# Batch sums of a two-layer graph network: whole 8 KB blocks in four slots, the squares shared between TensorE, ScalarE and VectorE

## The chip, the cores and the metric

The kernel runs on one core of a Trainium2 chip. A core has TensorE (PE; its weight loads are shown apart as PEld), VectorE (DVE), ScalarE (ACT), GpSimd (POOL) and SyncE (SP), and 16 DMA engines that all queues share. The metric is device time of one execution, in microseconds (us); lower is better. Times quoted for the kernel before are three runs and one profiled execution.

## The reference, cut to what matters

```python
# x: 100000 x 64, 25000 edges (src, dst)
h = relu(layernorm(x))
x = x + mlp4(concat(segsum(w*h[src], dst), segsum(w*h[dst], src), h))
h = relu(layernorm(x))
for layer in (1, 2):
    z   = concat([h[dst], h[src], edge_attr])
    m   = sigmoid(z @ Wf + bf) * softplus(z @ Ws + bs)
    agg = segment_sum(m, dst, 100000)             # 100000 x 64
    mu, var = mean(agg, axis=0), var(agg, axis=0) # over all nodes
    h   = relu((agg - mu) * rsqrt(var + 1e-5) * gamma + beta + h)
out = x + h
```

What the change touches is `mean` and `var` of `agg` over 100000 nodes, one 64-wide sum of squares for each of the two layers. (The plain sum of `agg` comes from the messages and isn't touched.)

## The kernel before, in words

The program is written engine by engine, with semaphores between the engines; the order on each engine is the order in which its block is written. Its stages, one after the other: a message stage (POOL gathers and scatters), a multi-layer perceptron over 25 batches of nodes, then for each of the two layers `i` an edge loop of 50 groups of 500 edges and a **pass** over the whole aggregate table, and at the end a last stage that writes the output.

- **Edge loop** (PE from L1287, DVE from L809, ACT from L1079, POOL from L558). POOL gathers rows of 64 floats by index, 8 gathers for a group (`gather`, L432), two groups ahead, and scatters 4 times for a group (L438). Each scatter waits for the one before. The indices of a gather are made by ACT: `copy(g_idx[:, n], ...)` for the groups 0 and 1 of a layer stands at the head of the layer's turn (L1084 and L1085). ACT also runs the activations of the loop.
- **Pass** (`agg_block` on SP, L356; `d_block` on PE, L1347). The table lies as 125 partitions of 800 node columns of 64 floats. SP reads it in 25 blocks of 32 columns (8 KB in each partition, 1.024 MB a block), every block as two halves of 4 KB in each partition. A half is two DMAs (`halves`, L267): partitions 0 to 111, and 112 to 124. There are two block buffers, so four halves, and a half is read again into its place when PE has counted up `d_used` for it. PE multiplies each pair of columns by itself (128x128, one matmul with the same tile as weights and as moving data) and adds all up in `psum[0]`; the diagonal holds the sums of squares. An fp32 matmul shows in the trace as two MATMUL and two LDWEIGHTS records, so a block of 16 matmuls has 32 of each.
- **After the pass** (L878 to L900): DVE takes the diagonal (L881, tile `bn_x`), PE sums over partitions (L1360), and DVE makes scale and offset of the layer in some 20 small instructions (`bn_s`, `bn_done`). In layer 2, DVE scales the gathered rows with the first layer's result (L827, `c_xc`), which also frees the buffers that POOL's gathers of group 2 fill.
- While the first pass runs, POOL may already gather groups 0 and 1 of layer 2, as soon as ACT has made their indices and all scatters have landed.
- **Last stage** (from L904): loads of 8 KB in each partition from three tables, and a store, for each of 25 blocks; DVE is busy nearly all the time.

`halves` sets how every one of these transfers is cut, and `by_pairs` (L116) writes a loop over block pairs with a hardware counter.

Of the kernel before, what the change touches and what calls it, by code (L numbers as in the profile page):

```python
# [25 lines left out]
ALU = mybir.AluOpType  # L26
ACT = mybir.ActivationFunctionType
AX = mybir.AxisListType
# [34 lines left out]
def past(n, k):  # L63

    return not isinstance(n, int) or n >= k
# [74 lines left out]
def gnn_kernel(nc, x, src, dst, attr, ew, mlp, conv, out, y_tab, x1_tab, agg_tab):  # L140
    ctx = ExitStack()
    with ctx:
# [78 lines left out]
        for name in ("l_x1", "l_keep", "l_a1", "l_a2", "l_xc", "l_sq"):  # L221
# [38 lines left out]
            c_v c_vals c_sidx c_scattered dve_back d_in00 d_in01 d_in10 d_in11 loads_conv d_used  # L260
# [22 lines left out]
        D_PER = (32 * (NB - NB // 2), 32 * (NB // 2))  # L283
# [3 lines left out]
        def _(sp):  # L287
# [64 lines left out]
            for i in range(2):  # L352

                sp.wait_ge(S["c_scattered"], 16 * ECOL * (i + 1))

                def agg_block(m, b, i=i):  # L356
                    n = i * NB + m
                    for h in range(2):

                        if i or past(m, 2):  # L360
                            sp.wait_ge(S["d_used"], 2 * (n - 2) + h + 1)
                        halves(sp, blk[b][:, h * HB:(h + 1) * HB], agg_v[i][:, bass.ds(m * BLK * D + h * HB, HB)],
                               S[f"d_in{b}{h}"])

                by_pairs(sp, NB, agg_block)
# [274 lines left out]
        def _(dve):  # L640
# [168 lines left out]
            for i in range(2):  # L809
# [67 lines left out]

                dve.wait_ge(S["loads_conv"], 16 * N_LOADS_CONV)  # L878
                step.begin(0)
                dve.wait_ge(S["d_used"], 2 * NB * (i + 1))  # L880
# [266 lines left out]


# [32 lines left out]
        def _(pe):  # L1181
# [105 lines left out]
            for i in range(2):  # L1287
# [59 lines left out]
                def d_block(m, b, i=i):  # L1347
                    for j in range(BLK // 2):
                        if j % (BLK // 4) == 0:
                            pe.wait_ge(S[f"d_in{b}{j * 4 // BLK}"], i * D_PER[b] + (m - b) * 16 + 32)  # L1350
                        pair_ = blk[b][0:P, j * 128:(j + 1) * 128]
                        last = t_.matmul(psum[0][:, 0:128], pair_, pair_, start=not past(m, 1) and j == 0,  # L1352
                                         stop=isinstance(m, int) and m == NB - 1 and j == BLK // 2 - 1)
                        if j % (BLK // 4) == BLK // 4 - 1:
                            last.then_inc(S["d_used"], 1)

                by_pairs(pe, NB, d_block)
                pe.wait_ge(S["bn_ready"], 2 * (i + 1))
                for h in range(2):
                    last = t_.matmul(psum[1][0:P, h * 128:(h + 1) * 128], ones[:, 0:P], bn_x[:, h], start=True,  # L1360
                                     stop=True)
# [48 lines left out]
```

## Time and profile before

| | us |
|---|---|
| runs | 5832.06, 5848.29, 5863.72 |
| median of the runs | 5848.29 |
| span of the profiled execution | 5836.0 |
| first pass, first load issued to DVE's L881 | 3916.35 to 4032.12 |
| second pass, the same | 5139.99 to 5246.02 |

The page of the profile gives the span alone for the profiled execution, from its first to its last instruction; it is 12.3 us below the median of the three runs, and inside their spread of 31.7 us. All times within the execution are counted from the span's start. Granted clock is TensorE's: 1.00 is 2.4 GHz and 0.50 is 1.2 GHz. DMA share is the mean busy share of the 16 DMA engines, and GB/s what they moved.

### The profile page before, as it was taken

How to read it: one execution, taken by the hardware profiler on the slowest of the kernel's cores; microseconds unless marked ns; L12 is line 12 of the kernel's file. 1: busy time of each engine (PE TensorE's matmuls, PEld its weight loads, DVE VectorE, ACT ScalarE, POOL GpSimd, SP SyncE). 2: the span in 40 equal slices, each digit the busy share in tenths (PEclk: the TensorE clock that was granted, in tenths of full speed). 3: DMA queues.
4: the chain of work that ended last, by engine and by line, in shares of the span. 5: the costliest groups of instructions: out<-in, count | busy, mean ns of one | idle time of the engine just before them, and what ended most of it. 6: DMA issues, size and time to landing. Idle time of an engine off the chain costs nothing. (4 is left out here: it accounts for less than half of the span.)

```text
span 5836.0 us, 57393 instructions
## 1 busy us (share of the span) xinstructions
PE 3144.8 (54%) x14308; PEld 2230.4 (38%) x14308; DVE 2661.5 (46%) x5653; ACT 1572.9 (27%) x3101; POOL 3969.9 (68%) x3511
## 2 busy tenths in 40 slices
PE   3334333333358889897444444438444444366767
PEld 2222222222236776676333333327333333262222
DVE  4333433433346676674444344311222222208998
ACT  0111111111035565564333233211222222202222
POOL 5888888888754454452788888852888888605664
PEclk9555555555578898897555555558555555587878
DMA  6111111111133333332111111126111111176665
GB/s 207 17 17 17 17 17 17 17 17 17 15 89 132 107 121 127 112 115 85 26 18 18 18 18 18 18 44 150 19 19 19 19 19 19 15 177 184 189 174 154
DMA packets 448032, 379.61 MB, mean 65 GB/s; under 512 B 391019, under 2 KB 391519, under 8 KB 426003
## 3 DMA queue, kind: packets, MB, share of 16 engines
q1 hardware_dynamic: 55390, 310.44, 17.5%
q0 software_dynamic: 390400, 67.21, 11.5%
q8 instruction: 64, 1.05, 0.1%
q14 instruction: 90, 0.74, 0.0%
q10 hardware_dynamic: 2088, 0.17, 0.0%
HBM read 218.54 MB, written 156.03 MB: 64 GB/s over the span
## 5 line engine op out<-in xcount | busy, mean ns | idle before, releaser
L1189 PE MATMUL bank<-ident,e_key 125*125 125x125 f32 x1600 | 443.3, 438 | 1294.1 <-DVE same L834 757.7
L438 POOL DMA_INDIRECT agg_tab<-v_buf,s_idx x400 | 805.1, 2013 | 213.5 <-issue 129.3
L438 POOL DMA_INDIRECT y_tab<-v_buf,s_idx x400 | 804.5, 2011 | 156.0 <-issue 108.5
L1189 PEld LDWEIGHTS bank<-ident,e_key 125*125 125x125 f32 x1600 | 368.5, 325 | 1341.4 <-DVE same L834 775.9
L432 POOL DMA_INDIRECT e_buf<-agg_tab,g_idx x400 | 489.9, 1225 | 223.3 <-issue 219.7
L432 POOL DMA_INDIRECT e_buf<-in_x,g_idx x400 | 508.6, 1272 | 171.7 <-issue 121.3
L432 POOL DMA_INDIRECT e_buf<-x_tab,g_idx x400 | 505.7, 1264 | 134.9 <-issue 111.5
L1274 PE MATMUL bank<-w_blk,area 128*125 128x128 f32 x3200 | 505.9, 306 | 0.0
L988 ACT ACTIVATE g_idx<-end_i 125x8 int32 (+1 forms) x150 | 30.9, 208 | 1653.6 <-DMA e_buf<-agg_tab,g_idx 631.0
L1274 PEld LDWEIGHTS bank<-w_blk,area 128*125 128x125 f32 x3200 | 423.8, 206 | 102.0 <-issue 102.0
L485 POOL TENSOR_SCALAR m_stat<-m_stat 125x32 f32<-125x32 f32 (+3 forms) x408 | 93.9, 230 | 525.2 <-DVE m_stat L756 463.2
L1221 PE MATMUL bank<-w_cen,s_t 128*125 128x64 f32 x800 | 205.3, 406 | 452.0 <-ACT s_t L988 452.0
L1221 PEld LDWEIGHTS bank<-w_cen,s_t 128*125 128x125 f32 x800 | 170.2, 300 | 562.0 <-ACT s_t L988 497.2
L726 DVE TENSOR_TENSOR s_idx<-r_tmp,e_key 125x8 int32<-125x8 f32 x50 | 8.4, 167 | 759.6 <-DMA y_tab<-v_buf,s_idx 759.5
L756 DVE TENSOR_REDUCE m_stat<-area 125x8 f32<-125x512 f32 x400 | 272.0, 680 | 180.5 <-ACT area L1065 174.5
L610 POOL TENSOR_TENSOR area<-area,bn_s 125x2048 f32<-125x2048 f32 x50 | 249.7, 5014 | 123.1 <-DMA area<-agg_tab 123.1
L1243 PE MATMUL bank<-ident,area 125*128 125x125 f32 x1600 | 248.2, 298 | 114.9 <-DVE area L771 111.9
L1073 ACT ACTIVATE area<-bank,shift,gain 128x500 f32<-128x500 f32 x400 | 283.7, 766 | 63.2 <-PE bank L1243 60.3
L1313 PE MATMUL bank<-ident,e_buf 125*128 125x125 f32 x400 | 109.6, 429 | 309.5 <-DVE e_buf L845 225.0
L1352 PE MATMUL bank<-blk 125*128 125x128 f32 x1600 | 201.9, 284 | 118.4 <-DMA blk<-agg_tab 115.5
L1321 PEld LDWEIGHTS bank<-w_fs,zt 128*125 128x125 f32 x800 | 177.2, 325 | 218.4 <-ACT zt L1111 141.6
L821 DVE TENSOR_REDUCE tiny<-e_buf 125x8 f32<-125x512 f32 x50 | 34.3, 686 | 492.4 <-DMA e_buf<-x_tab,g_idx 492.4
(171 smaller groups left out, 7401.7 us busy)
## 6 DMA issues: line engine op xcount, KB each, us to landing
agg_tab<-zeros SPq DMA_DIRECT2D x52, 992.0 KB, 11.6
blk<-agg_tab SPq DMA_DIRECT2D x100, 448.0 KB
area<-agg_tab SPq DMA_DIRECT2D x50, 896.0 KB
y_tab<-zeros SPq DMA_DIRECT2D x26, 992.0 KB, 20.8
area<-y_tab SPq DMA_DIRECT2D x25, 896.0 KB
x_tab<-area SPq DMA_DIRECT2D x25, 896.0 KB
area<-x_tab SPq DMA_DIRECT2D x25, 896.0 KB
out<-blk SPq DMA_DIRECT2D x25, 896.0 KB
```

Of the source, the lines that this page charges most:

```text
L432: g.indirect_dma_start(out=rows[:, b, k, e, :], out_offset=None, in_=tab[0:N, :], in_offset=bass.IndirectOffsetOnAxis(ap=g_idx[:, b, e, k: ...
L438: g.indirect_dma_start(out=tab[:, :], out_offset=bass.IndirectOffsetOnAxis(ap=s_idx[:, b, e, k:k + 1], axis=0), in_=vals[:, b, k, e, :], i ...
L610: g.tensor_tensor(out=cols(part[b][0:P]), in0=cols(part[b][0:P]), in1=bn_s[:, i, 0, :].unsqueeze(1).to_broadcast([P, BLK, D]), op=ALU.mult ...
L756: v.tensor_reduce(out=m_stat[:, u, 1, q * GC:(q + 1) * GC], in_=cols(z_sq[u][0:P, q * W:(q + 1) * W]), axis=AX.X, op=ALU.add).then_inc(S[f ...
L1073: a.activation(h_t[u][:, q * W:q * W + Q * P], psum[4 * u + q][:, 0:Q * P], ACT.Tanh, bias=shift[:, l:l + 1], scale=gain[:, l:l + 1]).then ...
L1189: return t_.matmul(bank[0:P, at_c:at_c + P], e_key[:, b, e, k:k + 1].to_broadcast([P, P]), idp, start=True, stop=True)
L1221: last = t_.matmul(psum[4 + k % 2][0:P, e * D:(e + 1) * D], s_t[:, k % 2, e * P:(e + 1) * P], w_cen[:, 0, :], start=True, stop=True)
L1243: last = t_.transpose(bank[:, a * P:(a + 1) * P], source[0:P, q * W + a * 128:q * W + (a + 1) * 128], idp)
L1274: last = t_.matmul(bank[q][0:P, a * 128:(a + 1) * 128], h_t[u][:, q * W + a * P:q * W + (a + 1) * P], w_blk[:, l, :], start=False, stop=(a ...
L1313: last = t_.transpose(psum[2][:, k * P:(k + 1) * P], hw[:, b, k].rearrange("p e d -> p (e d)"), idp)
L1321: last = t_.matmul(psum[4 + b][0:P, k * 128:(k + 1) * 128], zt[:, k * P:(k + 1) * P], w_fs[:, i, :], start=False, stop=(k == GT - 1))
L1352: last = t_.matmul(psum[0][:, 0:128], pair_, pair_, start=not past(m, 1) and j == 0, stop=isinstance(m, int) and m == NB - 1 and j == BLK ...
```

## The change

The pass reads whole blocks of 8 KB in each partition into four places (the two block buffers, the upper half of `e_buf`, and `v_buf`). TensorE multiplies only the first 20 of the 32 columns (10 matmuls a block). ScalarE squares the other 12 columns (768 floats in each partition) into one of two buffers, and VectorE adds them to a running sum; after the last block VectorE reduces that sum to 64 values, and one more small matmul adds it to the sum over partitions. A place is read again when both PE (`d_used`) and ACT (`d_sq`) have gone through it. The loops over blocks are written out.

```diff
-        D_PER = (32 * (NB - NB // 2), 32 * (NB // 2))
+        d_slot = [blk[0], blk[1], e_buf[:, 2:4, :].rearrange("p a w -> p (a w)"),
+                  v_buf[:, :, :].rearrange("p a w -> p (a w)")]
...
+        D_PE = 20
+        d_squares = [e_buf[0:P, 1, 0:(BLK - D_PE) * D],
+                     same[:, :, :, :].rearrange("p a b w -> p (a b w)")[:, 0:(BLK - D_PE) * D]]
+        d_sum = dve_e[:, :, :, :].rearrange("p a k d -> p (a k d)")
@@ sync
-                def agg_block(m, b, i=i):
+                for m in range(NB):
                     n = i * NB + m
-                    for h in range(2):
-                        if i or past(m, 2):
-                            sp.wait_ge(S["d_used"], 2 * (n - 2) + h + 1)
-                        halves(sp, blk[b][:, h * HB:(h + 1) * HB], agg_v[i][:, bass.ds(m * BLK * D + h * HB, HB)],
-                               S[f"d_in{b}{h}"])
-                by_pairs(sp, NB, agg_block)
+                    if m >= 4:
+                        sp.wait_ge(S["d_used"], n - 3)
+                        sp.wait_ge(S["d_sq"], n - 3)
+                    halves(sp, d_slot[m % 4], agg_v[i][:, m * BLK * D:(m + 1) * BLK * D], S[f"d_in{m % 4}"])
@@ vector, after the edge loop of layer i
+                for m in range(NB):
+                    n = i * NB + m
+                    dve.wait_ge(S["d_sq"], n + 1)
+                    if m == 0:
+                        v.tensor_copy(d_sum, d_squares[n % 2]).then_inc(S["d_acc"], 1)
+                    else:
+                        dve.wait_ge(S["d_acc"], n)
+                        v.tensor_tensor(out=d_sum, in0=d_sum, in1=d_squares[n % 2], op=ALU.add)\
+                            .then_inc(S["d_acc"], 1)
+                dve.wait_ge(S["d_acc"], NB * (i + 1))
+                v.tensor_reduce(out=bn_w[:, 9, :], in_=d_sum.rearrange("p (c d) -> p d c", d=D), axis=AX.X, op=ALU.add)\
+                    .then_inc(S["d_red"], 1)
...
-                dve.wait_ge(S["d_used"], 2 * NB * (i + 1))
+                dve.wait_ge(S["d_used"], NB * (i + 1))
@@ scalar, after the edge loop of layer i
+                for m in range(NB):
+                    n = i * NB + m
+                    act.wait_ge(S[f"d_in{m % 4}"], d_loads[i][m])
+                    wait(act, S["d_acc"], n - 1)
+                    a.activation(d_squares[n % 2], d_slot[m % 4][0:P, D_PE * D:], ACT.Square).then_inc(S["d_sq"], 1)
@@ tensor
-                def d_block(m, b, i=i):
-                    for j in range(BLK // 2):
...
-                by_pairs(pe, NB, d_block)
+                for m in range(NB):
+                    pe.wait_ge(S[f"d_in{m % 4}"], d_loads[i][m])
+                    for j in range(D_PE // 2):
+                        pair_ = d_slot[m % 4][0:P, j * 128:(j + 1) * 128]
+                        last = t_.matmul(psum[0][:, 0:128], pair_, pair_, start=m == 0 and j == 0,
+                                         stop=m == NB - 1 and j == D_PE // 2 - 1)
+                    last.then_inc(S["d_used"], 1)
                 pe.wait_ge(S["bn_ready"], 2 * (i + 1))
-                for h in range(2):
-                    last = t_.matmul(psum[1][0:P, h * 128:(h + 1) * 128], ones[:, 0:P], bn_x[:, h], start=True,
-                                     stop=True)
+                pe.wait_ge(S["d_red"], i + 1)
+                t_.matmul(psum[1][0:P, 0:128], ones[:, 0:P], bn_x[:, 0], start=True, stop=False)
+                t_.matmul(psum[1][0:P, 0:D], ones[0:P, 0:P], bn_w[:, 9, :], start=False, stop=True)
+                last = t_.matmul(psum[1][0:P, 128:256], ones[:, 0:P], bn_x[:, 1], start=True, stop=True)
```

The change moves ACT's instructions between the two layers. Before, ACT's order from the last values of layer 1 (`v_buf<-bank`) to the first indices of layer 2 (`g_idx`) is this:

```order
L1132 ACTIVATE v_buf<-bank 125x256
L988 ACTIVATE s_idx<-to_i 125x4
L988 ACTIVATE v_buf<-bank 125x4x64
L988 ACTIVATE g_idx<-end_i 125x8 x2
L988 ACTIVATE e_key<-end_f 125x8
```

In the changed kernel, the end of the first pass on ACT reads as follows (L1169 is the new square of 768 floats, L1005 is the old L988):

```order
L1169 ACTIVATE e_buf<-blk 125x768
L1169 ACTIVATE same<-blk 125x768
L1169 ACTIVATE e_buf<-e_buf 125x768
L1169 ACTIVATE same<-v_buf 125x768
L1169 ACTIVATE e_buf<-blk 125x768
L1005 ACTIVATE g_idx<-end_i 125x8 x2
L1005 ACTIVATE e_key<-end_f 125x8
```

The 25 squares of the first pass now stand between the last values of layer 1 and the first indices of layer 2. On PE, the end of the first pass was this (the second and third rows close the loop over block pairs):

```order
L1352 MATMUL bank<-blk 128x128 x32
L122 REGISTER_ALU
L122 COMPARE_AND_BRANCH
L1352 MATMUL bank<-blk 128x128 x16
L1360 MATMUL bank<-bn_x,ones 125x128 x2
L1189 MATMUL bank<-ident,e_key 125x125 x4
```

and is now

```order
L1374 MATMUL bank<-blk 128x128 x20
L1374 MATMUL bank<-e_buf 128x128 x10
L1374 MATMUL bank<-v_buf 128x128 x10
L1374 MATMUL bank<-blk 128x128 x10
L1380 MATMUL bank<-bn_x,ones 125x128
L1381 MATMUL bank<-bn_w,ones 125x64
L1382 MATMUL bank<-bn_x,ones 125x128
```

so that a block has 10 matmuls in the place of 16, and one matmul of 64 columns comes in after the pass.

## Rows read from the trace of the kernel before

**Rows 1.** The page's chain that ended last, shares of the span by line.
```profile
POOL e_buf L432 5%; POOL agg_tab L438 2%; PE bank L1352 2%; DMA blk<-agg_tab 2%; DMA agg_tab<-v_buf,s_idx 1%; DVE blk L934 1%; DVE f_stat L630 1%; DVE f_stat L949 1%; DVE f_stat L923 1%; DVE f_stat L627 1%; DVE f_stat L952 1%; DMA e_buf<-agg_tab,g_idx 0%; DVE f_stat L924 0%; DVE f_stat L631 0%; DMA area<-x_tab 0%
```

**Rows 2.** Timeline, both passes, first load and first DVE row: start, us, engine.
```profile
3916.35 0.32 SPq L269 DMA_DIRECT2D blk<-agg_tab  x1
...
4032.12 0.29 DVE L881 TENSOR_TENSOR bn_x<-bank,ident 128x128 f32<-128x128 f32 x1 [167.93 <-PE bank L1352]
...
5139.99 0.31 SPq L269 DMA_DIRECT2D blk<-agg_tab  x1
...
5246.02 0.29 DVE L881 TENSOR_TENSOR bn_x<-bank,ident 128x128 f32<-128x128 f32 x1 [158.25 <-PE bank L1352]
```

**Rows 3.** Windows, passes: length, busy by engine, granted clock, DMA share, GB/s.
```profile
3916.00:3942.00 26.00, 18.00 (x131) 17.08 (x132) 0.00 (x0) 0.21 (x1) 19.42 (x16) 0.83 0.99 220
...
3950.00:4028.00 78.00, 74.00 (x587) 67.84 (x585) 0.00 (x0) 0.00 (x0) 0.00 (x0) 1.00 1.01 237
5158.00:5218.00 60.00, 58.60 (x491) 56.26 (x490) 0.00 (x0) 0.00 (x0) 0.00 (x0) 1.00 0.99 261
5218.00:5241.00 23.00, 22.46 (x178) 20.41 (x177) 0.00 (x0) 0.00 (x0) 0.00 (x0) 1.00 1.02 247
...
5140.80:5148.00 7.20, 3.53 (x16) 3.56 (x17) 0.00 (x0) 0.00 (x0) 0.00 (x0) 0.50 1.00 269
```

**Rows 4.** Windows, bursts of four 8 KB blocks issued at once, in two stages.
```profile
1646.50:1650.00 3.50, 0.00 (x0) 0.00 (x0) 0.00 (x0) 1.41 (x3) 0.91 (x1) 0.50 1.07 304
1650.00:1661.50 11.50, 0.00 (x0) 0.00 (x0) 4.66 (x3) 0.25 (x1) 2.46 (x3) 0.50 1.01 232
...
5256.50:5269.00 12.50, 0.00 (x0) 0.00 (x0) 2.47 (x2) 3.71 (x2) 5.63 (x2) 0.50 1.00 244
```

**Rows 5.** Windows of 0.5 us, first burst: granted clock, DMA share, GB/s.
```profile
1650.50:1651.00 0.50, 0.50 0.77 115
...
1655.00:1655.50 0.50, 0.50 0.69 131
```

**Rows 6.** Windows, PE alone, second pass: length, busy (MATMUL records), clock, DMA, GB/s.
```profile
5144.50:5149.50 5.00, 5.00 (x23) 0.50 0.85 219
5150.00:5157.00 7.00, 7.00 (x64) 0.99 0.72 217
```

**Rows 7.** Groups by form: shapes, count, busy us, mean ns, idle before.
```profile
L1102 ACT ACTIVATE e_buf<-e_buf 125x512 f32<-125x512 f32 x50 | 31.2, 624 | 3.3 <-DVE e_buf L824 3.3
...
L1152 ACT ACTIVATE area<-area 125x2048 f32<-125x2048 f32 x25 | 47.8, 1911 | 285.1 <-POOL area L604 285.1
...
L851 DVE TENSOR_TENSOR e_buf<-e_buf,area 125x512 f32<-125x512 f32 x50 | 34.4, 689 | 0.0
...
L839 DVE TENSOR_REDUCE tiny<-e_buf 125x8 f32<-125x512 f32 x50 | 34.3, 685 | 16.4 <-ACT e_buf L1102 16.4
...
L949 DVE TENSOR_REDUCE f_stat<-area 125x32 f32<-125x2048 f32 x25 | 57.0, 2278 | 0.0
...
L1340 PE MATMUL bank<-msg,same 125*125 125x64 f32 x800 | 188.7, 414 | 0.0
```

**Rows 8.** Timeline, ACT, POOL and DVE around the first pass.
```profile
3876.75 0.30 ACT L988 ACTIVATE g_idx<-end_i 125x8 int32<-125x8 int32 x2
...
3917.25 1.26 POOL L432 DMA_INDIRECT e_buf<-agg_tab,g_idx  x1 [3.03 <-issue]
...
3940.04 1.21 POOL L432 DMA_INDIRECT e_buf<-agg_tab,g_idx  x1 [0.30 <-issue]
...
4038.59 0.69 DVE L827 TENSOR_TENSOR e_buf<-e_buf,bn_s 125x512 f32<-125x512 f32 x1
...
4040.30 1.21 POOL L432 DMA_INDIRECT e_buf<-agg_tab,g_idx  x1 [99.06 <-issue]
```

**Rows 9.** Waits, layer 2's edge loop (4030 to 5140): total us, times, longest.
```profile
POOL e_buf L432 <- issue: 212.1, 372, 99.1
```

**Rows 10.** Windows, last stage.
```profile
5302.30:5826.00 523.70, 374.37 (x764) 132.30 (x763) 503.89 (x462) 141.91 (x141) 321.79 (x69) 0.81 0.61 178
```

More of the change, by code:

```diff
@@ L259, in gnn_kernel @@
             c_idx c_slots c_rows0 c_rows1 c_xc c_sq c_hw c_keep c_r c_same c_ht c_zt c_att c_atc c_z c_act c_msg
-            c_v c_vals c_sidx c_scattered dve_back d_in00 d_in01 d_in10 d_in11 loads_conv d_used
+            c_v c_vals c_sidx c_scattered dve_back d_in0 d_in1 d_in2 d_in3 loads_conv d_used d_sq d_acc d_red
             bn_ready bn_sum bn_done
@@ L282, in gnn_kernel @@
         N_LOADS_CONV = 2 * (2 * (1 + 2 * GT) + 2)
-        D_PER = (32 * (NB - NB // 2), 32 * (NB // 2))
+        d_slot = [blk[0], blk[1], e_buf[:, 2:4, :].rearrange("p a w -> p (a w)"),
+                  v_buf[:, :, :].rearrange("p a w -> p (a w)")]
+        d_loads = [[0] * NB, [0] * NB]
+        for m in range(2 * NB):
+            d_loads[m // NB][m % NB] = 32 * sum(1 for k in range(m + 1) if k % NB % 4 == m % NB % 4)
+        D_PE = 20
+        d_squares = [e_buf[0:P, 1, 0:(BLK - D_PE) * D],
+                     same[:, :, :, :].rearrange("p a b w -> p (a b w)")[:, 0:(BLK - D_PE) * D]]
+        d_sum = dve_e[:, :, :, :].rearrange("p a k d -> p (a k d)")
         @block.sync
@@ L1344, in _ @@
                 pe.wait_ge(S["c_same"], GT * EG * (i + 1))
-                def d_block(m, b, i=i):
-                    for j in range(BLK // 2):
[L1349 to L1355, printed above, removed]
-                by_pairs(pe, NB, d_block)
+                for m in range(NB):
[5 more added lines that the diff above has]
+                    last.then_inc(S["d_used"], 1)
                 pe.wait_ge(S["bn_ready"], 2 * (i + 1))
-                for h in range(2):
-                    last = t_.matmul(psum[1][0:P, h * 128:(h + 1) * 128], ones[:, 0:P], bn_x[:, h], start=True,
-                                     stop=True)
+                pe.wait_ge(S["d_red"], i + 1)
+                t_.matmul(psum[1][0:P, 0:128], ones[:, 0:P], bn_x[:, 0], start=True, stop=False)
+                t_.matmul(psum[1][0:P, 0:D], ones[0:P, 0:P], bn_w[:, 9, :], start=False, stop=True)
+                last = t_.matmul(psum[1][0:P, 128:256], ones[:, 0:P], bn_x[:, 1], start=True, stop=True)
                 last.then_inc(S["bn_sum"], 1)
```

## The prediction, made before the changed kernel ran

> **What bounds the kernel now.** I read the chain that ended last first, for where the passes stand in the whole: the matmul of the pass and the transfers into `blk` hold about 2% each, and POOL's gathers and scatters are the largest entries by line [rows 1]. So the passes matter little, and POOL matters beside them. The timeline then gives the size of what can be won: the first pass takes 4032.12 - 3916.35 = 115.8 us and the second 5246.02 - 5139.99 = 106.0 us [rows 2], together 221.8 us or 3.8% of the span. Half a per cent of the kernel (0.5%) is 29.2 us, about the least that a measurement can tell from no change here; the passes would have to get a fifth shorter to show.
>
> Third, the windows, for what limits a pass. For 78 us of the first pass the 16 DMA engines are busy all the time (share 1.01) at 237 GB/s, while PE is busy 74.0 of 78.0 us; in the second pass there are 60 us at 261 GB/s with PE busy 58.6, and then 23 us at 247 GB/s with share 1.02 [rows 3]. So PE and the transfers are within a few per cent of each other, and in the first pass the transfers are the later ones. Taking work from PE uncovers the transfers at once. **What decides is whether whole 8 KB blocks in four places move faster than halves of 4 KB in two.**
>
> **The transfers.** A pass reads 25 x 125 x 8192 B = 25.6 MB. The trace of before holds the same kind of transfer in a deep queue: four blocks of 8 KB in each partition, issued at once, at the start of the perceptron stage and of the last stage. Each burst begins at 304 GB/s or so, and then runs at 232 GB/s (share 1.01) and 244 GB/s (share 1.00) [rows 4]. Within them the rate falls to 115 and 131 GB/s once in a block of some 4 us [rows 5]; the cut into 112 and 13 partitions, which the change keeps, is my guess for that. So the nearest rows put the new rate between 232 (the lowest of the bursts) and 269 GB/s (the first four halves of the second pass, queued at once [rows 3]). I take 245, between the bursts and the steady halves of the two passes, and keep both ends.
>
> Against this stands a rule of the Trainium skill ("DMA: Bandwidth & Descriptors", section "Bandwidth"): a transfer of 1 MB reaches 341 GB/s, and a kernel should gather its transfers into at least that. By it 25.6 MB take an estimated 75.1 us, the two passes together 79.2 x 2 = 158.4 us, and the kernel would gain 48 us; the bursts do not agree with it here.
>
> **PE, ACT and DVE in a pass.** At granted clock 0.99 PE gets through 64 records in 7.0 us, and at 0.50 through 23 in 5.0 us [rows 6]. The 20 records of a block's 10 matmuls are so 2.2 us at full clock and 4.35 us at half. A block at 245 GB/s takes 1.024 MB / 245 = 4.18 us, so at full clock PE is hidden. ACT's square of 768 floats lies between 624 ns for 512 and 1911 for 2048, by length 0.84 us; DVE's add is 689 ns x 768/512 less a little fixed part, 0.96; both are hidden in 4.18 us but for the last block. DVE's reduce of 768 lies between 685 ns for 512 and 2278 for 2048, 0.95 us [rows 7]. After the last landing 0.84 + 0.96 + 0.95 = 2.75 us follow, and with some 0.45 for the landing and three handovers 3.2 us; PE's 2.2 us run beside them. From first issue to first bytes I count 0.9 us: the second pass issues at 5139.99 [rows 2], and from 5140.80 on the engines are fully busy [rows 3].
>
> A pass is then 0.9 + 25.6/0.245 = 104.5 + 3.2 = **108.6 us**. The first pass gains 115.8 - 108.6 = 7.2 us and the second loses 108.6 - 106.0 = 2.6: -4.6 us in all. The extra matmul of 64 columns is one more of 0.41 us in each pass by its nearest row [rows 7]: +0.8. The extra copy, semaphores and written-out loops cost nothing on the path: SP issues a block's two loads in under 1 us of 4.18.
>
> **What the change moves on ACT.** Before, ACT makes the indices of layer 2's groups 0 and 1 at 3876.75, ahead of the pass, and POOL issues their 16 gathers from 3917.25 to 3941.25 (the last starts at 3940.04 and takes 1.21), under the pass. POOL then idles 99.06 us, until DVE's L827 has read group 0, and goes on at 4040.30 [rows 8]. In the edge loop that follows, POOL's gaps before gathers are 212.1 us in 372, one of them that 99.1, so the others are 0.30 us each: POOL issues without a stop, and sets the pace of layer 2 [rows 9]. In the changed program the 25 squares of the pass stand ahead of the index copies on ACT. **The 16 gathers lose their cover.** With L the landing of the last block: square 0.84, indices 0.30, POOL's start about 1.0 (L827 ends at 4039.28, POOL starts at 4040.30 [rows 8]), then 16 x 1.52 = 24.3 us (from 3917.25 to 3940.04 are 15 steps), so group 2 starts at L + 26.4. With the gathers done in time it would start at L + 3.2 + 0.4 + 8.2 (from L881 at 4032.12 to 4040.30 [rows 2, 8]) = L + 11.8. POOL is **14.6 us** later, and since it has no slack in the loop (its last scatters wait for each other, but start as much later), layer 2 ends that much later. In the second pass nothing of the kind follows: the last stage starts with loads that wait for `bn_done`.
>
> **Sum:** -4.6 + 0.8 + 14.6 = +10.8 us. On the profiled span that is 5836.0 + 10.8 = 5846.8; the span is 12.3 us below the median of the runs, 5848.3, from which I count: **5859 us**. With 232 GB/s a pass takes 114.4 us and the sum is +22.4; with 269 it takes 99.3 and the sum is -7.8. The forecast's own range is therefore 5840 to 5871, all of it within half a per cent.
>
> **The rivals.**
> - *Deeper queue and longer rows lift the rate.* For: each burst begins at 304 GB/s [rows 4], and the second pass held 261 for 60 us with PE just busy [rows 3]. Against: both bursts fall after some 3.5 us though two and more blocks are still queued. At 304 GB/s a pass is 84.2 + 4.1 = 88.3 us, -45.2 us for both, +15.4 for the gathers and the matmul: -29.8, 5818 us. It decides from 303 GB/s on. 17%.
> - *The deep queue is slower.* The dips of [rows 5] come once in a block; where every block has one and nothing else fills it, the rate falls below the steady halves. For: the burst's 232 against 237 to 261 [rows 3, 4]; against: 244 in the other burst. The lowest window of a pass, with the gathers beside it, is 220 GB/s [rows 3]: a pass then takes 116.4 + 4.1 = 120.5 us, +19.2 for both, +15.4: +34.6, 5883 us. It is told from no change from about 224 GB/s down. 10%.
> - *TensorE falls to half clock.* Its busy time in a block falls to 2.2 of 4.2 us. In the last stage, busy 374 of 524 us, it had a mean granted clock of 0.81 [rows 10], so it does fall there at times. At 4.35 us a block PE would be the later one: 0.9 + 4.2 for the first block, 25 x 4.35 and 0.4 are 114.2 us, +6.6 for both and +15.4: +22, 5870 us; but it would then be busy without a gap, and in the second pass the clock rose within 5.5 us of that [rows 6]. 8%. The Trainium skill ("TensorE: Matmul & The Clock Gate", section "HAM oscillation — how this bites in real kernels") speaks for this rival: matmuls that wait for a transfer in every tile start each tile at half clock.
> - *The change doesn't uncover the gathers*, because POOL's later start is taken up somewhere in layer 2: -3.8 us, 5844. Against: [rows 9]. 5%.
>
> **How the numbers follow.** The forecast has 60%. Faster by over 0.5% is the first rival alone, 17%; slower is the second and a part of the third, 13%; the rest, 70%, lies within. The range goes from 5810 (somewhat beyond 304 GB/s) to 5884 (220 GB/s) and leaves out about 2 in 10.
>
> **What would show it.** Right: windows of the pass with DMA share 1.0 at 232 to 269 GB/s and PE busy half the time; no POOL gather between the last scatter of layer 1 and the end of the first pass, then 16 in a row, and group 2 some 15 us after `bn_done` where it was 1.8 before. Wrong: 300 GB/s and more over whole passes, PE busy throughout at clock 0.50, or gathers under the first pass.

## The result: 0.5% slower, and the profile after

| | before | after | after, second series |
|---|---|---|---|
| median of the runs, us | 5840.59 (7 runs) | 5874.33 (7 runs) | 5867.12 (9 runs), beside 5838.22 (28 runs) of before |
| ratio, 95% interval | | 1.0054 (1.0041 to 1.0067) | 1.0041 (1.0024 to 1.0057) |

The changed kernel is slower by 33.7 us in the first series and by 28.9 in the second. The second series was the last of the experiments below; its profile is `after_again` here.

One profiled execution of each gives the stages. Perceptron is from the start of the message stage's last scatter to layer 1's first gather; layer 1 from there to the first load of the first pass; a pass from its first load issued to DVE's `bn_x`; layer 2 from there to the first load of the second pass.

| us | before | after | after_again |
|---|---|---|---|
| message stage | 1641.4 | 1642.5 | 1641.1 |
| perceptron | 1137.2 | 1164.1 | 1139.3 |
| layer 1 | 1137.8 | 1137.3 | 1135.0 |
| first pass | 115.8 | 114.7 | 114.1 |
| layer 2 | 1107.9 | 1126.0 | 1124.7 |
| second pass | 106.0 | 110.8 | 110.4 |
| last stage | 590.0 | 591.7 | 600.8 |
| span | 5836.0 | 5887.2 | 5865.3 |

The perceptron's code is the same in both. Its 27 us more in `after` did not come back in `after_again`, and the other kernels below, with the same code there, took 1126.9 to 1153.8 us. It is spread between executions. The stages that the change touches (the two passes and layer 2) give -1.1 + 18.1 + 4.8 = **+21.8 us** in `after`, and -1.7 + 16.8 + 4.4 = +19.5 in `after_again`.

The timeline of the changed kernel, first load of each pass and DVE's `bn_x` (now L898), answers to [rows 2]:

```profile
3943.93 0.32 SPq L269 DMA_DIRECT2D blk<-agg_tab  x1
...
4058.60 0.28 DVE L898 TENSOR_TENSOR bn_x<-bank,ident 128x128 f32<-128x128 f32 x1
...
5184.61 0.31 SPq L269 DMA_DIRECT2D blk<-agg_tab  x1
...
5295.45 0.28 DVE L898 TENSOR_TENSOR bn_x<-bank,ident 128x128 f32<-128x128 f32 x1
```

The windows of the two passes answer to [rows 3]. Columns: stretch, its length, busy us (and records) of PE, PEld, DVE, ACT, POOL, granted clock, DMA share, GB/s.

```profile
3945.00:3971.00 26.00, 14.72 (x100) 13.99 (x100) 4.39 (x5) 4.21 (x5) 0.00 (x0) 0.79 1.01 253
3972.00:4050.00 78.00, 52.44 (x349) 48.88 (x348) 17.25 (x18) 14.48 (x18) 0.00 (x0) 0.86 1.00 234
5187.00:5247.00 60.00, 40.92 (x260) 38.32 (x260) 12.06 (x13) 10.96 (x13) 0.00 (x0) 0.79 1.02 244
5247.00:5285.00 38.00, 23.94 (x180) 22.12 (x180) 8.63 (x9) 7.59 (x9) 0.00 (x0) 0.96 1.01 250
```

PE is busy two thirds of the time where it was 74.0 of 78.0 and 58.6 of 60.0 us; the DMA share is 1.0 throughout, and the rate is 234 to 253 GB/s, not above the 237 to 261 of before. PE was uncovered, and the transfers set the pace. Reading by the microsecond at the end of the first pass shows two things more:

```profile
4045.00:4046.00 1.00, 1.00 (x6) 1.00 (x6) 0.00 (x0) 0.00 (x0) 0.00 (x0) 0.50 1.07 254
...
4051.00:4052.00 1.00, 1.00 (x9) 1.00 (x8) 0.00 (x0) 0.46 (x1) 0.00 (x0) 0.76 0.84 221
4052.00:4053.00 1.00, 1.00 (x11) 1.00 (x10) 0.58 (x1) 0.39 (x1) 0.00 (x0) 1.00 0.30 66
4053.00:4054.00 1.00, 1.00 (x10) 0.87 (x8) 0.38 (x1) 0.00 (x0) 0.00 (x0) 1.00 0.14 41
4054.00:4055.00 1.00, 0.06 (x1) 0.00 (x0) 0.00 (x0) 0.00 (x0) 0.00 (x0) 1.00 0.05 16
```

PE falls to half clock in some blocks (0.50 at 4045). And the pass doesn't end at once: from 4052 on a few engines still run, share 0.30, 0.14, 0.05, until the last block lands at 4055.36.

POOL's gathers and what releases them answer to [rows 8]; the brackets show the idle time before and its releaser. First POOL:

```profile
3939.81 1.98 POOL L443 DMA_INDIRECT agg_tab<-v_buf,s_idx  x1 [3.17 <-DMA agg_tab<-v_buf,s_idx]
4057.28 1.26 POOL L437 DMA_INDIRECT e_buf<-agg_tab,g_idx  x1 [115.50 <-ACT g_idx L1005]
4058.85 1.24 POOL L437 DMA_INDIRECT e_buf<-agg_tab,g_idx  x1 [0.30 <-issue]
...
4082.33 1.21 POOL L437 DMA_INDIRECT e_buf<-agg_tab,g_idx  x1 [0.30 <-issue]
```

then ACT, at the same place:

```profile
4055.36 0.84 ACT L1169 ACTIVATE e_buf<-blk 125x768 f32<-125x768 f32 x1 [2.98 <-DMA blk<-agg_tab]
4056.11 0.29 ACT L1005 ACTIVATE g_idx<-end_i 125x8 int32<-125x8 int32 x2
```

After layer 1's last scatter POOL stands idle for 115.50 us, released by ACT's index copy, which follows the last square. Sixteen gathers are then issued in a row, and group 2's first one starts at 4082.33, 23.7 us after `bn_x`; before it was 4040.30 - 4032.12 = 8.2. The groups by form answer to [rows 7]: shapes, count, busy us, mean ns.

```profile
L890 DVE TENSOR_TENSOR dve_e<-dve_e,e_buf 125x768 f32<-125x768 f32 x12 | 11.5, 959 | 41.3 <-ACT e_buf L1169 41.3
...
L1169 ACT ACTIVATE e_buf<-blk 125x768 f32<-125x768 f32 x7 | 5.9, 843 | 67.2 <-DMA blk<-agg_tab 67.2
...
L893 DVE TENSOR_REDUCE bn_w<-dve_e 125x64 f32<-125x768 f32 x1 | 1.4, 1450 | 0.0
```

### The profile page after: what moved, and what is told of

It is laid out like the page before. It is cut to its first block, busy times and chain, and to the rows that moved or that the text cites. A ratio compares the mean times of both kernels' runs of the same rounds, so it can differ in the third digit from the quotient of the medians.

```text
span 5887.2 us, 55777 instructions
## 1 busy us (share of the span) xinstructions
PE 3112.9 (53%) x13712; PEld 2202.0 (37%) x13712; DVE 2723.1 (46%) x5705; ACT 1617.0 (27%) x3151; POOL 3974.0 (68%) x3511
## 4 chain that ended last, share of the span: by engine, by line
issue 31%; POOL 31%; DMA 13%; PE 12%; DVE 10%; SPq 1%; ACT 1%; POOLq 0%; DVEq 0%; ACTq 0%
POOL e_buf L437 15%; POOL y_tab L443 10%; PE bank L1297 5%; POOL agg_tab L443 4%; DMA agg_tab<-v_buf,s_idx 4%; DMA blk<-agg_tab 3%; PE bank L1266 2%; DMA e_buf<-in_x,g_idx 2%; PE bank L1294 2%; DVE m_stat L761 2%; DVE area L776 1%; PE bank L1269 1%; DVE blk L951 1%; DVE f_stat L635 1%; DMA area<-in_x 1%
## 5 line engine op out<-in xcount | busy, mean ns | idle before, releaser
L1005 ACT ACTIVATE g_idx<-end_i 125x8 int32 (+1 forms) x150 | 30.9, 208 | 1636.1 <-DMA e_buf<-agg_tab,g_idx 613.3
L1336 PE MATMUL bank<-ident,e_buf 125*128 125x125 f32 x400 | 109.5, 429 | 312.2 <-DVE e_buf L850 228.1
L832 DVE TENSOR_TENSOR e_buf<-e_buf,bn_s 125x512 f32<-125x512 f32 x50 | 34.7, 694 | 501.2 <-DMA e_buf<-agg_tab,g_idx 501.2
L1266 PEld LDWEIGHTS bank<-ident,area 125*128 125x128 f32 x1600 | 202.7, 158 | 157.0 <-DVE area L776 156.9
```

The lines of the kernel that those rows point to most:

```text
L1266: last = t_.transpose(bank[:, a * P:(a + 1) * P], source[0:P, q * W + a * 128:q * W + (a + 1) * 128], idp)
L1336: last = t_.transpose(psum[2][:, k * P:(k + 1) * P], hw[:, b, k].rearrange("p e d -> p (e d)"), idp)
```

## The experiments

Runs of the kernel before lie up to half a per cent on either side of their median, so the mechanisms are read from the stages of one profiled execution each, and the medians only say whether the whole agrees. All stages at once (the ratio is to the kernel before on the same chip; "gathers" says whether the 16 gathers of layer 2 run beside the first pass):

| kernel | places, rows, cut | gathers | first pass | layer 2 | second pass | ratio (95%) |
|---|---|---|---|---|---|---|
| before | 4 x 4 KB, 112+13 | yes | 115.8 | 1107.9 | 106.0 | 1 |
| after | 4 x 8 KB, 112+13, shared | no | 114.7 | 1126.0 | 110.8 | 1.0054 |
| late_idx | as before | no | 106.9 | 1127.1 | 105.1 | 1.0011 (0.9990 to 1.0033) |
| early_idx | as after | yes | 120.1 | 1111.0 | 113.5 | 1.0030 (1.0009 to 1.0052) |
| four_pe | 4 x 8 KB, 112+13, PE alone | yes | 115.4 | 1107.9 | 110.4 | 1.0030 (1.0012 to 1.0049) |
| half_split | 4 x 4 KB, 112+13, shared | no | 103.7 | 1125.2 | 107.2 | 1.0047 (1.0024 to 1.0070) |
| eight_half | 8 x 4 KB, 112+13, PE alone | yes | 109.5 | 1108.4 | 102.9 | 0.9991 (0.9970 to 1.0012) |
| only_112 | 4 x 8 KB, 112 alone | yes | 100.5 | 1110.7 | 88.7 | 0.9927 (0.9898 to 0.9955) |
| contig_half | 4 x 4 KB, 112+13, neighbouring rows | yes | 114.6 | 1108.2 | 107.4 | 0.9999 (0.9979 to 1.0019) |
| contig_whole | 4 x 8 KB, 112+13, neighbouring rows | yes | 121.8 | 1109.9 | 111.9 | 1.0012 (0.9997 to 1.0026) |
| slabs_half | 8 x 4 KB, 128 | yes | 94.2 | 1109.1 | 93.3 | 0.9947 (0.9926 to 0.9968) |
| slabs_whole | 4 x 8 KB, 128 | yes | 95.3 | 1108.8 | 95.8 | 0.9961 (0.9944 to 0.9979) |
| share_eight | 8 x 4 KB, 112+13, shared | yes | 111.1 | 1110.3 | 100.9 | 1.0012 (0.9997 to 1.0027) |

How far a stage differs between single executions shows in the second pass of after, after_again and early_idx, which have the same code there: 110.8, 110.4 and 113.5 us. A difference of 3 us between two passes of this table therefore shows nothing by itself.

**The lost cover alone (late_idx): before, with one wait more.**

```diff
                 if i:
                     act.wait_ge(S["c_rows1"], EG * 64)
                     act.wait_ge(S["c_rows0"], EG * 64)
+                    act.wait_ge(S["d_used"], 2 * NB)
```

> The kernel before with one wait more: ACT makes layer 2's first two index tiles only once PE has finished the first pass. Theory (the lost cover of 16 gathers is what costs in layer 2): the stretch from the first pass's DVE row to the second pass's first load grows from 1107.9 to about 1124 us, the second pass stays at 106, the first may shorten by 1 to 3 us as no gathers run beside it, and the time is some 15 us (0.25%) above before, near 5856. Rival (POOL has slack in layer 2 and takes the delay up): the stretch stays within 3 us of 1108 and the time within 5 us of before.

Measured: layer 2 went from 1107.9 to 1127.1 us, so the price of the late indices is there, 19.2 us. But the first pass, now with no gather beside it, became shorter by 8.9 us where 1 to 3 were expected, and the median is only 7.3 us above before.

```profile
3912.00:3938.00 26.00, 22.08 (x174) 21.83 (x175) 0.00 (x0) 0.00 (x0) 0.00 (x0) 0.87 0.92 247
3938.00:4010.00 72.00, 70.69 (x575) 66.38 (x574) 0.00 (x0) 0.00 (x0) 0.00 (x0) 1.00 0.99 253
```

Beside [rows 3] these windows of the same pass run at 247 and 253 GB/s instead of 220 and 237. The prediction had counted the lost cover and not what the cover had cost. But not all of the 8.9 us can be laid to the gathers. In `before` their traffic is over by 3952: the DMA view of 3952 to 4028 has the loads' queue alone, and these still run at 236 GB/s.

```profile
DMA packets 5410, 17.97 MB, mean 236 GB/s; under 512 B 1024, under 2 KB 1024, under 8 KB 5410
...
q1 hardware_dynamic: 5410, 17.97, 100.7%
```

The 78 us at 237 GB/s would take 73 at late_idx's 253. So some 5 of the 8.9 us lie after the gathers, and what made them isn't shown.

**The change with the index copies ahead of the squares (early_idx).**

```diff
-                if i:
-                    act.wait_ge(S["c_rows1"], EG * 64)
-                    act.wait_ge(S["c_rows0"], EG * 64)
-                for n in range(2):
-                    copy(g_idx[:, n], group_of(end_i, n)).then_inc(S["c_idx"], 1)
+                if i == 0:
+                    for n in range(2):
+                        copy(g_idx[:, n], group_of(end_i, n)).then_inc(S["c_idx"], 1)
...
+                if i == 0:
+                    act.wait_ge(S["c_rows1"], EG * 64)
+                    act.wait_ge(S["c_rows0"], EG * 64)
+                    for n in range(2):
+                        copy(g_idx[:, n], group_of(end_i, n)).then_inc(S["c_idx"], 1)
                 for m in range(NB):
                     n = i * NB + m
                     act.wait_ge(S[f"d_in{m % 4}"], d_loads[i][m])
```

> The changed kernel with the two index tiles of layer 2 made by ACT ahead of its squares of the first pass. Theory: layer 2's stretch goes back from 1126.0 to 1108 to 1110 us, the first pass loses 1 to 3 us to the gathers that run beside it again, and the time falls by 14 to 17 us, to about 5858. Rival (the stretch is longer because of the new buffers or because of the written-out code): it stays near 1126 and the time near 5874.

Measured: layer 2 is back at 1111.0, as the theory had it, and the first pass rises from 114.7 to 120.1 with the gathers beside it, by more than the 1 to 3 us expected. The fall of 14 to 17 us in the whole isn't clear: the median is 26.2 us above before (17.5 by the ratio), where the changed kernel's was 33.7 and 28.9. The window of the first blocks, with POOL's 15 records, ran at 223 GB/s where `after` had 253:

```profile
3915.00:3941.00 26.00, 14.41 (x82) 13.71 (x83) 3.69 (x4) 3.70 (x5) 18.78 (x15) 0.74 1.05 223
```

With the gather term gone, the passes alone are 120.1 + 113.5 - 115.8 - 106.0 = 11.8 us longer than before. So the new way of reading the table is itself slower.

**The change without the sharing (four_pe) and the sharing without the change of blocks (half_split).** The first leaves the four 8 KB places and takes the squares of ACT and DVE away again:

```diff
-        D_PE = 20
+        D_PE = 32
...
-                    a.activation(d_squares[n % 2], d_slot[m % 4][0:P, D_PE * D:], ACT.Square).then_inc(S["d_sq"], 1)
```

The second has the sharing, on four places of 4 KB in the two old buffers:

```diff
-        d_slot = [blk[0], blk[1], e_buf[:, 2:4, :].rearrange("p a w -> p (a w)"),
-                  v_buf[:, :, :].rearrange("p a w -> p (a w)")]
+        NH, D_PE, HC = 2 * NB, 10, BLK // 2
+        d_slot = [blk[k // 2][:, (k % 2) * HB:(k % 2 + 1) * HB] for k in range(4)]
```

> The changed kernel's four places of 8 KB with all 32 columns on TensorE again; ACT and DVE do nothing in the pass, so the index tiles come early as before. Theory (transfers set the pace of a pass at 232 to 261 GB/s whoever squares): passes of 104 to 114 us, layer 2's stretch at 1108, time within 8 us of before (5833 to 5849). Rival (it is the shared squares that slow the pass): passes under 102 us, time under 5830.

> The changed kernel's sharing of the squares (10 of 16 columns on TensorE, 6 on ScalarE and VectorE) on the old half blocks of 4 KB in four half places (half the memory in flight). Theory (transfers set the pace, depth and length of rows don't matter): passes of 106 to 115 us as with 8 KB, layer 2's stretch near 1126, time within 6 us of the changed kernel (5868 to 5880). Rival (whole 8 KB blocks in a deep queue are the slower transfers): passes of 98 to 104 us and a time 10 to 20 us below the changed kernel.

Measured: with TensorE doing all squares on 8 KB blocks the second pass is 110.4 us, the same as with the sharing (110.8, 110.4). With sharing on 4 KB halves the passes are 103.7 and 107.2, beside 106.9 and 105.1 in late_idx, which also has no gathers beside the pass. **In these pairs the sharing moves the passes by some 3 us at most, in both directions**; early_idx, which has it, is 4.7 and 3.1 us slower than four_pe in the two passes. So it gains nothing on 8 KB blocks. Four_pe's passes are as its theory had them (115.4 is just above the range), but its median, 20 us above before, is not, and the stages hold only 4 of these. Half_split lies between its two theories: the first pass is the rival's, the second is the theory's, and its ratio, 1.0047, isn't clear of the changed kernel's. The 8 KB blocks cost 8 to 11 us in a first pass without gathers (114.7 against 106.9 and 103.7) and 3 to 6 in the second; only beside the gathers the first pass of four_pe, 115.4, is no longer than that of before. In four_pe's second pass PE is at 0.96 of its clock and busy 84 of 95 us, so the half clock seen in `after` isn't what makes that pass long:

```profile
5140.00:5235.00 95.00, 84.17 (x698) 81.06 (x699) 0.00 (x0) 0.00 (x0) 0.00 (x0) 0.96 1.01 252
```

**Deeper queue or longer rows (eight_half), from four_pe.**

```diff
-        d_slot = [blk[0], blk[1], e_buf[:, 2:4, :].rearrange("p a w -> p (a w)"),
-                  v_buf[:, :, :].rearrange("p a w -> p (a w)")]
+        d_slot = [t[:, h * HB:(h + 1) * HB] for t in
+                  (blk[0], blk[1], e_buf[:, 2:4, :].rearrange("p a w -> p (a w)"),
+                   v_buf[:, :, :].rearrange("p a w -> p (a w)")) for h in range(2)]
```

> Halves of 4 KB as before, but in eight places (the four places of the change, each cut in two); TensorE takes all columns, the gathers stay beside the first pass. Theory A (what costs is the depth: with 4 MB queued the sixteen DMA engines drift apart and the last ones run on alone): as with whole blocks on TensorE alone, first pass about 115, second about 110 us, and a last 3 us with DMA share falling below 0.2. Theory B (the length of the rows costs): as before, second pass 106 us, and a last drain of 1 us. Kernel: A 5858 +- 10, B 5843 +- 10.

Measured: the times are neither's, and better than both. The first pass took 109.5 us and the second 102.9, at 272 GB/s:

```profile
5141.00:5181.00 40.00, 39.12 (x327) 37.60 (x326) 0.00 (x0) 0.00 (x0) 0.00 (x0) 1.00 1.03 272
```

Theory A falls for the rate: the same 4 MB in the queue are fast when the rows are 4 KB. Beside the cut into 112 and 13 partitions it is the long row that costs, and PE, busy 39.1 of 40, is now nearly the later one. The drain of theory A came all the same, with 4 KB rows as in the changed kernel; here PE is still busy beside it:

```profile
5215.00:5216.00 1.00, 1.00 (x12) 1.00 (x11) 0.00 (x0) 0.00 (x0) 0.00 (x0) 1.00 0.78 238
5216.00:5217.00 1.00, 1.00 (x12) 1.00 (x11) 0.00 (x0) 0.00 (x0) 0.00 (x0) 1.00 0.30 102
5217.00:5218.00 1.00, 1.00 (x12) 1.00 (x11) 0.00 (x0) 0.00 (x0) 0.00 (x0) 1.00 0.15 57
5218.00:5219.00 1.00, 1.00 (x12) 1.00 (x11) 0.00 (x0) 0.00 (x0) 0.00 (x0) 1.00 0.02 8
```

**The small transfer taken away (only_112), from four_pe.** `cols` stands for the block's columns.

```diff
-                    halves(sp, d_slot[m % 4], agg_v[i][:, cols], S[f"d_in{m % 4}"])
+                    sp.dma_start(d_slot[m % 4][0:KA], agg_v[i][0:KA, cols]).then_inc(S[f"d_in{m % 4}"], 16)
```

> Whole blocks in four places, but only partitions 0 to 111 are loaded, one transfer a block instead of two, and TensorE multiplies 20 of the 32 columns of these; nothing squares the rest (left out: 13 of 125 partitions and 12 of 32 columns of the sums of squares). 22.9 MB a pass. Theory C (the cut into 112 and 13 partitions, my guess in the prediction, makes the dips and the long drain): no dip below 150 GB/s once a block, drain of 1 us, mean rate 260 GB/s or more: second pass 0.9 + 88 + 3 = 92 us. Rival (the cut has no part): 246 GB/s and the same drain of 3 us, second pass 0.9 + 93 + 6 = 100 us. First pass some 5 us above the second in both, with the gathers beside it.

Measured: second pass 88.7 us, below both. The rate with 8 KB rows is 269 to 282 GB/s, and the last bytes are in within some 2 us of the fall:

```profile
5133.00:5153.00 20.00, 13.84 (x100) 13.27 (x100) 0.00 (x0) 0.00 (x0) 0.00 (x0) 0.79 1.01 282
...
5173.00:5193.00 20.00, 14.54 (x118) 13.39 (x118) 0.00 (x0) 0.00 (x0) 0.00 (x0) 1.00 1.02 269
...
5216.00:5217.00 1.00, 1.00 (x12) 1.00 (x11) 0.00 (x0) 0.00 (x0) 0.00 (x0) 1.00 0.29 107
5217.00:5218.00 1.00, 1.00 (x10) 0.86 (x8) 0.00 (x0) 0.00 (x0) 0.00 (x0) 1.00 0.02 8
```

Theory C holds: with the transfer of 13 partitions, a tenth of the bytes, the rate is 234 to 253 GB/s in `after`, where TensorE had the same 10 matmuls a block, and without it 269 to 282. That ScalarE and VectorE don't square here isn't the reason: in four_pe they don't either, and it ran at 252. But a larger step is still to come with the slabs below, so the small transfer is a part of what holds the rate down and not all of it.

**Where in memory the rows lie (contig_half, contig_whole), from four_pe.** Contig_whole keeps the four places of 8 KB; contig_half has four of 4 KB in the two old buffers, as in half_split.

```diff
+        agg_c = [a[0:N, :].rearrange("(m p c) d -> m p (c d)", p=P, c=D_PE) for a in agg_tab]
...
-                    halves(sp, d_slot[m % 4], agg_v[i][:, cols], S[f"d_in{m % 4}"])
+                    halves(sp, d_slot[m % 4], agg_c[i][m], S[f"d_in{m % 4}"])
```

> Halves of 4 KB in the two old buffers and all on TensorE, as before, but each half is 2000 neighbouring rows of the table (0.5 MB in one piece, 4 KB for each partition) instead of 16 rows out of each of 125 stretches that lie 200 KB apart. Theory D (it is the memory that sets 240 to 256 GB/s, through the far-apart addresses): 270 GB/s or more, until TensorE's 25 x 3.5 x 2 / 2 = 88 us bound: second pass 95 to 100 us, first 105 to 110. Rival (the sixteen engines themselves set the pace, wherever they read): 106 and 116 us, as before. Kernel: D 5825, rival 5840, each +- 10.

> As with whole blocks in four places on TensorE alone, but each block is 4000 neighbouring rows (1 MB in one piece, 8 KB for each partition). Theory D (addresses far apart slow the transfers): 270 GB/s or more, second pass 95 to 102 us. Rival (engines set the pace, and the deep queue makes its long drain): 110 us, first pass 115, kernel 5858 +- 10, as without the neighbouring rows.

Measured: 114.6 and 107.4 us, 121.8 and 111.9: nothing gained. Theory D falls as long as the cut stays.

**128 partitions in one transfer (slabs_half, slabs_whole).** A sum of squares doesn't ask which row lies in which partition, so the table can be cut at will:

```diff
+        whole = N - REST * 16                            # REST = 106
+        d_src = [[a[0:whole, :].rearrange("(m p c) d -> m p (c d)", p=128, c=D_PE)[m] for m in range(NH - 1)]
+                 + [a[whole:N, :].rearrange("(p c) d -> p (c d)", p=REST)] for a in agg_tab]
...
-                    halves(sp, d_slot[m % 8], agg_v[i][:, cols], S[f"d_in{m % 8}"])
+                    sp.dma_start(d_tile(m), d_src[i][m]).then_inc(S[f"d_in{m % 8}"], 16)
```

> Eight places of 4 KB in each partition, all columns on TensorE, gathers beside the first pass, and the table is read in 48 slabs of 2048 neighbouring rows on all 128 partitions (one transfer each) and a rest of 1696 rows on 106; no transfer of 13 partitions is left. Theory E (the small second transfer costs in every shape): 280 GB/s, and with TensorE's 392 matmuls (some 86 us at full clock) below that, second pass 96 to 98 us, first 103. Rival (it costs only with 8 KB rows): 103 and 109 us as with 112 and 13 in eight places; there TensorE was busy 20.0 of 20 us in places, so it may hold both at 100. Kernel 5825 to 5835, below the kernel before by 5 to 15 us.

> As the slabs in eight places, but 24 slabs of 4096 rows with 8 KB in each partition in four places, and the rest of 1696 rows. Theory F (8 KB rows are slow only beside the transfer of 13 partitions): 272 to 280 GB/s as with 112 partitions alone, second pass 91.4 to 94 + 4 + TensorE's last block 3.5, about 100 us, first 106. Rival (8 KB rows are slow by themselves, and with 112 partitions alone something else, its smaller load on TensorE, made it fast): 110 and 115 us as with whole blocks on TensorE alone.

Measured: faster than the kernel before, by 28.1 us (0.9947) and 22.6 us (0.9961). Both went past what was expected. Windows of slabs_half, first pass with the gathers beside it, then second pass and a stretch of its end:

```profile
3924.00:3949.00 25.00, 22.45 (x181) 22.48 (x182) 0.00 (x0) 0.21 (x1) 18.82 (x16) 0.85 1.02 342
3949.00:4010.00 61.00, 61.00 (x549) 61.00 (x548) 0.00 (x0) 0.00 (x0) 0.00 (x0) 1.00 0.82 286
...
5128.00:5145.00 17.00, 15.30 (x124) 15.33 (x125) 0.00 (x0) 0.00 (x0) 0.00 (x0) 0.86 1.01 407
5145.00:5208.00 63.00, 63.00 (x567) 63.00 (x566) 0.00 (x0) 0.00 (x0) 0.00 (x0) 1.00 0.85 288
5208.00:5210.00 2.00, 2.00 (x20) 2.00 (x20) 0.00 (x0) 0.00 (x0) 0.00 (x0) 1.00 0.13 53
```

At first the transfers run at 342 GB/s beside the gathers, and at **407 GB/s** in the second pass, where nothing runs beside them. Then the places are full, PE is busy without a gap, and the engines wait for it (share 0.82 and 0.85). At the end the rest of 106 partitions moves at a share of 0.13, which PE, still busy, hides. The 16 gathers beside the first pass cost about 1 us here (94.2 against 93.3), where the transfers have slack. Slabs_whole, with 8 KB rows, has 348 beside the gathers:

```profile
3930.00:3955.00 25.00, 22.13 (x180) 22.16 (x181) 0.00 (x0) 0.21 (x1) 18.17 (x15) 0.86 1.02 348
```

How long one packet takes, in the DMA view (first all packets, then queue: packets, MB, share of 16 engines), for 40 us of the second pass of eight_half,

```profile
DMA packets 3262, 10.89 MB, mean 272 GB/s; under 512 B 610, under 2 KB 610, under 8 KB 3260
...
q1 hardware_dynamic: 3260, 10.86, 102.9%
```

and for the first 17 us of that of slabs_half:

```profile
DMA packets 1893, 6.92 MB, mean 407 GB/s; under 512 B 207, under 2 KB 207, under 8 KB 1892
...
q1 hardware_dynamic: 1892, 6.90, 101.1%
```

The packets under 512 B carry next to no bytes, so they are left out of the count: 16 x 40 us x 1.029 / (3260 - 610) = 0.248 us for a packet of 4 KB, and 16 x 17 x 1.011 / (1892 - 207) = 0.163 in slabs of 128 partitions. So the gain isn't fewer packets of rows; each is faster. The Trainium skill ("DMA: Bandwidth & Descriptors", section "Rules for kernel authors") asks for 128 partitions and 1 MiB or more in a transfer, and for one transfer of 128 partitions in place of two to disjoint halves; the slabs are in line with the first and the last, though neighbouring rows came with the 128 partitions, and slabs_half needed only 0.5 MB in a transfer, eight of them queued. The Trainium skill has 341 GB/s for 1 MB on 128 partitions (the same page, section "Bandwidth"); the 407 GB/s measured here with eight transfers queued is above that. Whether the 128 partitions or, with them, the neighbouring rows made the last step, from 282 with 112 partitions alone to 407, was not tried apart; with the cut in place neighbouring rows did nothing.

**The sharing on eight places (share_eight), from early_idx.** Edit as in eight_half, with `D_PE = 10` of 16 columns.

> The change's sharing (10 of 16 columns on TensorE, 6 on ScalarE and VectorE) on halves of 4 KB in eight places, with the index copies of layer 2 ahead of the squares. Theory G (once the transfers run at 272 GB/s TensorE, busy 20.0 of 20 us in eight places, is the later one, and the sharing uncovers the rest): second pass 0.9 + 94 + 3 = 98 us, first 104. Rival (transfers set the pace there too): 103 and 109 us, as in eight places on TensorE alone. Layer 2 at 1108 to 1111 us. Kernel 5830 +- 10 against 5836 +- 10.

Measured: 111.1 and 100.9 us, against 109.5 and 102.9 without the sharing. PE is busy 27 and 29 of 40 us and the rate is what it was, 260 and 273:

```profile
5153.00:5193.00 40.00, 27.24 (x184) 23.74 (x185) 9.85 (x18) 9.93 (x19) 0.00 (x0) 0.92 1.04 260
5193.00:5233.00 40.00, 28.87 (x211) 24.87 (x210) 11.73 (x21) 10.85 (x21) 0.00 (x0) 1.00 1.03 273
```

The rival holds by the rate; the second pass, 100.9, lies between the two. With the cut in place the sharing has next to nothing to uncover. With the slabs it would have: PE is busy without a gap from 5145 on, 19 us into the second pass. At 407 GB/s throughout, the bytes of a pass would take an estimated 25.6 / 0.407 = 63 us where the slabs' passes take 93 to 94; sharing on slabs was not tried. Its median is above what the stages say (passes and layer 2 together 7 us shorter than before), which also stays open.

**The changed kernel once more (after_again).**

> The changed kernel once more, for its stages in a second execution. If the 27 us in the perceptron stage, whose code is unchanged, are spread of that one execution: 1130 to 1147 us there, as in the other kernels, layer 2 again 1126, passes 115 and 111, kernel about 24 us above that of before. Rival (the changed program slows the perceptron stage, by where its instructions lie): 1164 us again.

Measured: perceptron 1139.3, layer 2 1124.7, passes 114.1 and 110.4, as the first theory expected. The median was 28.9 us above before, of which the touched stages hold 19.5, so the median is some 5 us above that theory's 24.

## Why the prediction was right, and which terms were mis-sized

The forecast was within 0.5% of before, at 5859 us; the measured 5874 lies within the range of 5810 to 5884, 0.54% above before, just past the border between no change and slower, a side that had been given 13%. It is 3 us beyond the narrower range of 5840 to 5871 that the forecast's own rates gave. Part of the nearness is luck: the forecast counts from 5848.3, the median of three runs, where seven gave 5840.6, and the change of +33.7 us is three times the +10.8 forecast. The mechanism was the one forecast: transfers set the pace of the passes, TensorE's relief is worth nothing, and layer 2 pays for the late indices. The terms:

- **Rate of the transfers, 245 GB/s: too high.** The first pass, from its first bytes some 0.9 us after 3943.93 to the last landing at 4055.36, took 110.5 us for 25.6 MB, 232 GB/s, the low end that the prediction kept. The second took, with the same 3.2 us behind the landing, 5295.45 - 3.2 - 5184.61 - 0.9 = 106.7 us, 240 GB/s. The windows ran at 234 to 253, and the longest of the first pass at 234; the long end of the queue (share 0.30 and less for 3 us) was not in the sum. So the passes gave -1.1 and +4.8 in place of -7.2 + 0.4 and +2.6 + 0.4.
- **Behind the landing, 3.2 us: right in sum, by two misses that cancel** (4055.36 to 4058.60 are 3.24). ACT's square was 843 ns for 840, DVE's add 959 for 960. DVE's reduce was 1450 ns for 950; its input is read in steps of 64 floats, and whether that is the reason no run tried. Counted from ACT's start at 4055.36 the three together are 3.25 us, so the handovers took next to nothing.
- **The gathers, 14.6 us: right in kind.** POOL started 1.9 us after the last landing, and 16 gathers took 4082.33 - 4057.28 = 25.05 us. Group 2 came 23.7 - 8.2 = 15.5 us later, and layer 2 grew by 16.8 to 18.1 (19.2 in late_idx). Where the further 1 to 3 us are lost in the loop was not traced.
- **What was left out: the price of the gathers beside the pass.** The first pass was 8.9 us shorter without them in late_idx, some 4 of which lie in the stretch where they ran, and 5.4 longer with them in early_idx. The prediction took the whole first pass of before as the measure for reading without gathers, though [rows 3] show 220 GB/s beside them and 237 to 261 without. In the first pass of the change this is hidden: what the lost gathers gave back, the 8 KB blocks took again, and -1.1 us came out.
- **The sum.** By the stages +21.8 and +19.5 us, against +10.8 forecast, and near the +22.4 that the prediction gives for 232 GB/s. The runs say +33.7 and +28.9. The last 9 to 12 us lie in no stage that the change touches; the perceptron and last stages vary by more than that between executions, and what the medians hold there stays open.

**The rivals.** *A higher rate* did not come with the change, but its limit was neither the queue nor the engines: slabs_whole has the same four places and 8 KB rows and starts at 348 GB/s beside the gathers. The prediction set the Trainium skill's 341 GB/s ("DMA: Bandwidth & Descriptors", section "Bandwidth") aside because the bursts of [rows 4] did not agree with it; those bursts have the same cut, and that figure was measured on 128 partitions. *The slower deep queue* came in part: 232 GB/s for 220, and in part by the cut that the prediction named as a guess at [rows 5]. Eight places of 4 KB show that depth alone isn't slow. *Half clock* was seen in part (mean granted clock 0.79 to 0.96 in the windows; 0.50 at 4045, 1.00 at 4052). The Trainium skill ("TensorE: Matmul & The Clock Gate", section "HAM oscillation — how this bites in real kernels") has every tile starting at half clock where matmuls wait for a transfer in every tile; the trace agrees for some blocks and not for all. It cost nothing that shows: four_pe, at 0.96, has the same second pass. *An absorbed gather delay* did not happen.

## What to carry to other kernels

Before work is taken from an engine that is busy 95% of a stage, ask how long the transfers would take alone; here they had the same length, and the way to shorten them was to cut the table into slabs of neighbouring rows on all 128 partitions, which a sum over rows allows for nothing. Work that runs beside a transfer-bound stage isn't free: price what it costs there before counting what its loss of cover costs. A burst in the trace that contradicts a known rate should be read for what it does differently, since it can carry the same fault as the code to be changed.

## What was not expected of the hardware

- A second transfer of 13 partitions beside one of 112 went with 234 to 253 GB/s with 8 KB rows, where 112 alone had 269 to 282; with 4 KB rows and as many bytes queued the two together had 272.
- Slabs of neighbouring rows on 128 partitions moved at 407 GB/s in the 17 us before PE held them back.
- Queues of 4 MB with the cut into 112 and 13 ended in some 3 us at a DMA share of 0.30 and less, with 8 KB rows (after) and with 4 KB rows (eight_half).
- Packets of 4 KB took 0.248 us on average in the transfers of 112 and 13 partitions and 0.163 in those of 128. The traces at hand don't say which part of a DMA engine's work became faster.
